# Projections in one fp32 pass, and the inverse sums of attention applied after probs @ values

**Trace summary.** One profiled execution on the slowest core, in us unless ns is written; L12 is line 12 of the kernel. 1 busy time (PEld: TensorE's weight loads), 2 busy tenths in 40 slices (PEclk: granted clock), 3 DMA queues, 4 the chain that ended last, 5 costly groups with the idle time before them and its releaser, 6 DMA issues.

```text
span 117.6 us, 2312 instructions; the slowest of 8 cores (116.8 to 117.7 us)
## 1 busy us (share of the span) xinstructions
PE 101.2 (86%) x811; PEld 85.2 (72%) x811; DVE 79.9 (68%) x201; ACT 73.2 (62%) x189; POOL 54.8 (47%) x51
## 2 busy tenths in 40 slices
PE   6948997579999587598899979987999999999980
PEld 6836997466968455355667959976889898999870
DVE  0319969988857999999986888999953334411260
ACT  5425459553798596588898659997356666522200
POOL 3403835903069596663350724999554444400000
PEclk9998599967999999999999999999999999999998
DMA  3999999999700979900000001955810000000004
GB/s 93 189 250 323 344 329 278 171 269 336 279 17 10 194 249 298 307 18 0 6 3 0 0 3 62 216 174 192 214 40 3 6 0 0 0 0 0 0 18 160
DMA packets 7789, 14.85 MB, mean 126 GB/s; under 512 B 994, under 2 KB 1250, under 8 KB 7650
## 3 DMA queue, kind: packets, MB, share of 16 engines
q1 hardware_dynamic: 7778, 14.71, 44.0%
HBM read 14.18 MB, written 0.52 MB: 125 GB/s over the span
## 4 chain that ended last, share of the span: by engine, by line
PE 57%; DVE 14%; ACT 13%; DMA 6%; issue 5%; SPq 1%; POOL 0%
PE psum L732 7%; PE psum L733 7%; PE psum L734 7%; DMA wk_raw<-wk 6%; PE psum L926 6%; PE psum L927 5%; PE psum L928 5%; ACT probs L370 4%; PE psum L837 3%; DVE probs_t L547 3%; DVE probs L558 3%; PE psum L782 2%; ACT w_fc_hi L405 2%; PE psum L788 2%; PE psum L785 2%
## 5 line engine op out<-in xcount | busy, mean ns | idle before, releaser
L312 POOL TENSOR_TENSOR w_proj_lo<-w_proj_raw,w_proj_hi 128x512 fp32r<-128x512 f32 x15 | 21.2, 1425 | 13.3 <-ACT w_proj_hi L405 13.3
L587 DVE TENSOR_TENSOR h_lo<-h,h_hi 128x256 fp32r<-128x256 f32 (+1 forms) x19 | 12.0, 637 | 17.4 <-ACT h_hi L416 15.7
L370 ACT ACTIVATE probs<-probs,negmax 128x256 f32<-128x256 f32 x32 | 15.9, 499 | 10.2 <-DVE negmax L540 10.0
L414 ACT ACTIVATE h<-psum,cols 128x256 f32<-128x256 f32 (+1 forms) x19 | 8.5, 446 | 15.6 <-PE psum L734 14.5
L733 PE MATMUL psum<-y_lo,w_fc_hi 128*128 128x256 f32 x52 | 14.7, 282 | 0.0
L732 PE MATMUL psum<-y_hi,w_fc_hi 128*128 128x256 f32 x52 | 14.6, 282 | 0.0
L734 PE MATMUL psum<-y_hi,w_fc_lo 128*128 128x256 f32 x52 | 14.5, 279 | 0.0
L300 POOL TENSOR_TENSOR probs<-probs,inv_sum 128x512 f32<-128x512 f32 x8 | 8.3, 1040 | 12.2 <-DVE inv_sum L552 12.2
L926 PE MATMUL psum<-w_proj_hi,h_hi 128*128 128x512 f32 x30 | 12.3, 410 | 1.3 <-DVE h_lo L587 1.2
L928 PE MATMUL psum<-w_proj_hi,h_lo 128*128 128x512 f32 x30 | 11.8, 394 | 0.0
L927 PE MATMUL psum<-w_proj_lo,h_hi 128*128 128x512 f32 x30 | 11.8, 393 | 0.0
(11 more groups left out here) (121 smaller groups left out, 247.2 us busy)
## 6 DMA issues: line engine op xcount, KB each, us to landing
w_fc_raw<-fc SPq DMA_DIRECT2D x16, 256.0 KB, 7.8
w_proj_raw<-proj SPq DMA_DIRECT2D x16, 256.0 KB, 6.6
wk_raw<-wk SPq DMA_DIRECT2D x4, 256.0 KB, 6.9
wq_raw<-wq SPq DMA_DIRECT2D x4, 256.0 KB, 7.7
wv_raw<-wv SPq DMA_DIRECT2D x4, 256.0 KB, 7.7
wc_raw<-wc SPq DMA_DIRECT2D x1, 1024.0 KB, 11.4
ctx_raw<-ctx_t SPq DMA_DIRECT2D x2, 256.0 KB, 4.4
res<-x SPq DMA_DIRECT2D x2, 256.0 KB, 7.0
```

The source lines that it names most:

```text
L312: pool.tensor_tensor(lo[:], raw[:], hi[:].bitcast(fp32), ALU.subtract).then_inc(s["tile_low_pool"], 1)
L370: act.activation(probs[:, u % 2, hh, :], probs[:, u % 2, hh, :], ACT.Exp, bias=negmax[:, u % 2, hh:hh + 1], scale=-1.0, accum_out=sums[:, ...
L587: dve.tensor_tensor(h_lo[:, i % 4, first:last], h32[:, n % 3, first:last], h_hi[:, i % 4, first:last].bitcast(fp32), ALU.subtract).then_in ...
```

**Starting point.**

| what | value |
|---|---|
| median of 3 runs | 119.43 us (119.16 to 119.61) |
| the profiled execution, its own time | 119.62 us |
| its span (slowest core; all cores 116.8 to 117.7) | 117.6 us |
| TensorE matmul busy | 101.2 us (86%) |
| VectorE, ScalarE, GpSimd busy | 79.9, 73.2, 54.8 us |
| exponential of a head (L370) | 499 ns, x32 |
| reading of a head's scores (L540) | 411 ns, x32 |
| copy of transposed probabilities, VectorE (L547) | 679 ns, x7 |
| granted TensorE clock of the core shown | 1.00 |

**Reference program.**

```python
x = layer_norm(hidden_states, ln1_w, ln1_b)
q = (x @ q_w + q_b)                       # split into 16 heads
k = (encoder_hidden_states @ k_w + k_b)
v = (encoder_hidden_states @ v_w + v_b)
scores = jnp.einsum('bhqd,bhkd->bhqk', q, k) * scale
scores = jnp.where(mask, scores, mask_value)
attn = jax.nn.softmax(scores, axis=-1)
out = jnp.einsum('bhqk,bhkd->bhqd', attn, v)
hidden = out @ cproj_w + cproj_b + hidden_states
y = layer_norm(hidden, ln2_w, ln2_b)
y = jax.nn.gelu(y @ fc_w + fc_b, approximate=True)
return hidden + (y @ proj_w + proj_b)
```

**Patch.** K, Q and V are no longer split: each is one pass of fp32 matmuls on the loaded weights, the loaded context and x as the layer norm leaves it. The probabilities are transposed as the exponentials leave them. GpSimd spreads the inverse sums of a unit over the 32 columns of each head (`inv_wide`), TensorE transposes that into the second 128 columns of the bank of probs @ values, ScalarE copies it to SBUF (`inv_t`) and VectorE multiplies the product in PSUM by it, before the high and low parts are made. The gelu is made for the high part first and then once more in place in PSUM, from which the low part is subtracted. The loads are reordered, twice as many weight tiles have a place of their own, and the orders of work on all engines are written anew. The diff is cut to its core.

```diff
--- before.py
+++ after.py
@@ -60,7 +60,7 @@
         STREAM.append(("proj", _i - PROJ_LAG))
 READY = 2 * EARLY
 
-OWN = 10
+OWN = 20
 
 
...
+        w_at = [at(4 * TILE) for _ in range(3)]
+        wk_sb, wq_sb = [sb(n, [P, G, KT, P], fp32, o) for n, o in zip(("wk_sb", "wq_sb"), w_at)]
+        wv_sb = sb("wv_sb", [P, KT, D], fp32, w_at[2])
         wc_hi, wc_lo, wc_raw, *_ = weight("wc", [P, KT, D])
         places = [(at(TILE), at(TILE)) for _ in range(OWN)]
-        for hi_at, lo_at in (wk_at, wq_at, wv_at):
-            places += [(hi_at + n * TILE, lo_at + n * TILE) for n in range(KT)]
+        for here in w_at:
+            places += [(here + 2 * n * TILE, here + (2 * n + 1) * TILE) for n in range(2)]
         FREED = len(places)
         places += places[:len(STREAM) - FREED]
...
             load_wk(0)
             load_ctx(1)
+            load_wk(1)
             load_x(0)
-            load_wk(1)
             load_x(1)
+            load_wk(2)
             sp.dma_start(cols[:, :], cols_in).then_inc(s["cols_loaded"], 16)
             sp.dma_start(mask_raw[0:1, :], mask).then_inc(s["mask_loaded"], 16)
-            load_wk(2)
             load_wk(3)
             load_wq(0)
+            for k in range(KT):
+                sp.dma_start(wv_sb[:, k], wv[k]).then_inc(wv_loaded[k], 16)
             load_wq(1)
-            for k in range(KT):
-                sp.dma_start(wv_raw[:, k], wv[k]).then_inc(wv_loaded[k], 16)
             load_wq(2)
...
+            def spread_inverse(u):
+
+                pool.wait_ge(s["sums_inverted"], u + 1)
+                need(pool, "pv_mm", u - 1)
+                pool.tensor_copy(inv_wide[:, u % 2], inv_sum[:, u % 2, :].rearrange("p (h o) -> p h o", o=1).to_broadcast([P, GH, HD])).then_inc(s["inv_spread"], 1)
 
             def wc_low(k):
...
                 pool.tensor_tensor(res[:, t, :], res[:, t, :], c_bias, ALU.add).then_inc(s["cb_added"], 1)
             wc_low(0)
-            normalise_probs(2)
             wc_low(1)
-            wc_low(2)
-            normalise_probs(3)
-            wc_low(3)
-            for u in range(4, UNITS):
-                if u < 6:
+            for u in range(2, UNITS):
+                spread_inverse(u)
+                if u < 4:
+                    wc_low(u)
+                elif u < 6:
                     tile_low(EARLY + u - 4)
-                normalise_probs(u)
 
...
+                act.wait_ge(s["pv_mm"], u + 1)
+                need(act, "att_scaled", u)
+                act.activation(inv_t[:, :], psum[:, PV_BANK[u], P:2 * P], ACT.Copy).then_inc(s["inv_copied"], 1)
+
             def attention_high(u):
                 t, g = unit(u)
-                act.wait_ge(s["pv_mm"], u + 1)
+                act.wait_ge(s["att_scaled"], u + 1)
                 act.activation(att_hi[:, t, g, :], psum[:, PV_BANK[u], 0:P], ACT.Identity,
                                bias=cols[:, VB + g:VB + g + 1]).then_inc(s["att_split_hi"], 1)
 
...
@@ -410,23 +388,9 @@
                 half = i // 4 % 2 * LQ
                 bank = psum[:, i % 4, half + first:half + last]
                 bias = cols[:, FCB + i:FCB + i + 1]
-                need(act, "h_split_lo", n - 2)
-                act.activation(h32[:, n % 3, first:last], bank, ACT.Gelu_apprx_tanh, bias=bias).then_inc(s["gelu_made"], 1)
                 need(act, "proj_mm", i - 3)
                 act.activation(h_hi[:, i % 4, first:last], bank, ACT.Gelu_apprx_tanh, bias=bias).then_inc(s["h_split_hi"], 1)
-
-            def ctx_high(n):
-                act.wait_ge(ctx_loaded[n], 16)
...
             act.wait_ge(s["cols_loaded"], 16)
             k_high(0)
-            wk_high(2)
             k_high(1)
-            wk_high(3)
-
+            k_high(2)
             act.wait_ge(s["x_tr"], 1)
             for k in range(2):
                 ins = act.activation(x_aff[:, k, :], psum[:, 0, k * LQ:(k + 1) * LQ], ACT.Identity,
                                      scale=cols[:, LN1W + k:LN1W + k + 1], bias=cols[:, LN1B + k:LN1B + k + 1])
             ins.then_inc(s["x_aff_act"], 1)
-            k_high(2)
-            act.wait_ge(s["x_aff_act"], 1)
-            act.activation(x_hi[:, 0:2, :], x_aff[:, 0:2, :], ACT.Copy).then_inc(s["x_hi_act"], 1)
-            wq_high(0)
-            wq_high(1)
             k_high(3)
-            wv_high(0)
-            wv_high(1)
             q_high(0)
-            wv_high(2)
-            wv_high(3)
+            exps(0, range(GH))
             q_high(1)
-            exps(0, range(GH))
-            wq_high(2)
             exps(1, range(GH))
             copy_probs_t(0, 0)
-            wq_high(3)
             q_high(2)
-            act.wait_ge(s["wc_loaded"], 16)
             for k in range(KT):
-                act.activation(wc_hi[:, k], wc_raw[:, k], ACT.Copy).then_inc(s["wc_split_hi"], 1)
+                wc_high(k)
             for u in range(1, UNITS - 1):
-                exps(u + 1, range(0, 2))
+                exps(u + 1, range(0, 3))
+                copy_inverse(u - 1)
+                exps(u + 1, range(3, GH))
+                attention_high(u - 1)
                 if u == 1:
                     q_high(3)
-                attention_high(u - 1)
-                exps(u + 1, range(2, GH))
+                if u == UNITS - 2:
+                    act.activation(act_scratch[:, :], ident[:, 0:1], ACT.Gelu_apprx_tanh)
                 copy_probs_t(u, 0)
                 if 2 <= u < 4:
                     tile_high(EARLY + u - 2)
             copy_probs_t(UNITS - 2, 1)
             copy_probs_t(UNITS - 1, 0)
-            act.activation(act_scratch[:, :], ident[:, 0:1], ACT.Gelu_apprx_tanh)
+            copy_inverse(UNITS - 2)
             attention_high(UNITS - 2)
+            affine_y(0)
+            copy_inverse(UNITS - 1)
             attention_high(UNITS - 1)
-            affine_y(0)
             for j in range(EARLY + 2, READY):
                 tile_high(j)
...
-            def normalise_probs(u):
-
-                dve.wait_ge(s["sums_inverted"], u * 2 + 1)
-                for hh in range(2):
...
+            def invert_sums(u):
+                dve.wait_ge(s["probs_made"], u * GH + GH)
+                need(dve, "inv_spread", u - 1)
+                dve.reciprocal(inv_sum[:, u % 2, :], sums[:, u % 2, :]).then_inc(s["sums_inverted"], 1)
+
+            def scale_attention(u):
+                bank = psum[:, PV_BANK[u], 0:P]
+                dve.wait_ge(s["inv_copied"], u + 1)
+                dve.tensor_tensor(bank, bank, inv_t[:, :], ALU.mult).then_inc(s["att_scaled"], 1)
 
             def attention_low(u):
...
@@ -581,11 +529,11 @@
 
             def h_low(n):
                 i, first, last = PIECES[n]
+                half = i // 4 % 2 * LQ
                 dve.wait_ge(s["gelu_made"], n + 1)
-                dve.wait_ge(s["h_split_hi"], n + 1)
                 need(dve, "proj_mm", i - 3)
-                dve.tensor_tensor(h_lo[:, i % 4, first:last], h32[:, n % 3, first:last], h_hi[:, i % 4, first:last].bitcast(fp32),
-                                  ALU.subtract).then_inc(s["h_split_lo"], 1)
+                dve.tensor_tensor(h_lo[:, i % 4, first:last], psum[:, i % 4, half + first:half + last],
+                                  h_hi[:, i % 4, first:last].bitcast(fp32), ALU.subtract).then_inc(s["h_split_lo"], 1)
 
...
+            for t in range(QT):
+                dve.wait_ge(x_loaded[t], 16)
+                layer_stats(t, "ln1")
+                layer_moments(t, "ln1")
+            for t in range(QT):
+                dve.wait_ge(s["ln1_rstd"], t + 1)
+                normalise(t, "x_normed")
+            dve.wait_ge(s["cols_loaded"], 16)
...
-            dve.wait_ge(s["cols_loaded"], 16)
-            k_low(0)
...
-            dve.wait_ge(s["x_aff_dve"], 1)
-            dve.tensor_copy(x_hi[:, 2:4, :], x_aff[:, 2:4, :]).then_inc(s["x_hi_dve"], 1)
-            subtract_high(x_lo[:, 2:4, :], x_aff[:, 2:4, :], x_hi[:, 2:4, :], "x_hi_dve", 1, "x_split_lo")
-            subtract_high(x_lo[:, 0:2, :], x_aff[:, 0:2, :], x_hi[:, 0:2, :], "x_hi_act", 1, "x_split_lo")
-            wq_low(0)
-            k_low(2)
             k_low(3)
             dve.wait_ge(s["mask_mm"], 1)
             dve.tensor_scalar(mask_row[:, :], psum[:, MASK_BANK, 0:LK], MASKED, -MASKED, ALU.mult, ALU.add).then_inc(s["mask_ready"], 1)
             q_low(0)
-            wv_low(2)
-            wv_low(3)
+            scores_out(0)
+            invert_sums(0)
+            copy_values(0)
             q_low(1)
-            scores_out(0)
-            invert_sums(0, 0)
-            invert_sums(0, 1)
-            normalise_probs(0)
-            wq_low(2)
-            copy_values(0)
             scores_out(1)
             copy_probs_t(0)
-            invert_sums(1, 0)
-            invert_sums(1, 1)
-            normalise_probs(1)
+            invert_sums(1)
             q_low(2)
             copy_values(1)
             for u in range(1, UNITS - 1):
                 scores_out(u + 1)
```

(127 more changed lines are left out.)

60 lines of the change are left out of this document (9 added, 51 removed).

**Forecast.** It took VectorE and ScalarE passing work to each other to pace the attention loop and TensorE to bound the MLP. Start 2.5 to 3 us, loop 1.5, tail nothing: 4.4 us gained, 115.0 us, range 112.4 to 117.6.

**Effect.** The edit saved 2.7% of the run time.

The kernel after takes 116.22 us (median of 4 runs, 115.95 to 116.30) against 119.52 us for the kernel before, measured beside it: a ratio of 0.973, 95% interval 0.970 to 0.976, or 3.3 us less.

What follows compares the result with a forecast made beforehand.

Steps and rivals of the forecast that it cites:

- The two terms put at nothing: End of attention (tail) and MLP: the forecast expected neither gain nor loss in either.
- The MLP stays bound by TensorE: MLP: TensorE remains the limit, and the gelu working in PSUM neither gains nor loses, 0 us.
- dearer on TensorE by about 4 us: Projections: single-pass fp32 K, Q and V together cost TensorE about 4 us more than three passes.
- the third unit's readings should come 2 to 3 us earlier: Start of attention: VectorE reads the third unit's scores 2 to 3 us earlier than before.
- scores 3 us earlier: Start: without operand splits, group 0's first scores come about 3 us earlier than at 21.96 us.
- 1 us for V and Q: Start: dearer V and Q, standing between the first scores, eat about 1 us of the lead.
- turns of 4.1 to 4.3 us: Attention loop: the new serial chain takes 4.1 to 4.3 us a unit against 4.54.
- every turn of before lasts 4.54 us: Attention loop before: the 4.54 us between two neighbouring units' starts was taken for the five units left.
- 0.75 us a unit: Attention loop: VectorE loses the normalisation of probabilities, put at 0.75 us a unit.
- the moved part of the output projection: End of attention: Project_c of group 3 leaves the tail, gaining 0.7 us.
- the longer chain: End of attention: the longer chain behind the last unit takes back the 0.7 us gained there.
- The strongest case for the other side: Attention loop: serial chain makes a unit 5 us, with dearer V and Q 120.5 us; chance of slower 0.04.

**Why the prediction held, and where its steps did not.**

The forecast was 115.0 us in a range of 112.4 to 117.6, and 116.22 us was measured: 3.3 us gained where 4.4 were expected. That it fell so near was in part luck. By the stages of the cores shown, the forecast had 2.5 to 3 us up to the third unit's reading, 1.5 in the five turns of the attention loop from there, nothing at the end of attention and nothing in the MLP. Measured were 1.48, 1.35, minus 1.89 and 2.31 us. The two terms put at nothing are the two largest errors, and they nearly cancel.

**Main cause.** The kernel is faster mainly because VectorE's subtractions of the low part of h no longer take both operands from SBUF beside GpSimd. The largest single gain, 2.3 us, comes from this in the MLP, where the forecast had none. With nothing changed but the gelu (high part first, second result in PSUM instead of SBUF) the kernel before takes 117.16 us (median of 117.05, 117.16 and 118.54) instead of 119.9 beside it, and the stretch from the second hidden add to the last add of the output 47.47 us instead of 49.74. With that edit alone taken back in the kernel after, the time is 118.7 to 119.2 us and the stretch 49.76. The failed step was "The MLP stays bound by TensorE; its gelu now works in PSUM and should neither gain nor lose". At the head of the MLP TensorE waited for VectorE's low parts of h, which took 0.9 to 1.5 us each instead of 0.3 to 0.4 while GpSimd subtracted from SBUF beside them. The waits were in the trace of the kernel before (1.2 us for `h_lo` by the view of the waits, 2.2 us counted from start to start of TensorE's products), and so was the sign of the cause: a mean of 739 ns for the 128x128 form of the subtraction, longer than the 588 ns of the form twice as large, against 424 ns for a 128x256 add with a PSUM operand. With GpSimd's subtractions in the MLP cut to the first columns and the second gelu in SBUF, the low parts took 0.28 and 0.43 us but for one that met another operation of GpSimd, the stretch 47.43 us, and the time was 116.0 us. The Trainium skill, page SBUF — State Buffer, section "Who interferes with whom", says that a VectorE instruction with two SBUF inputs contends with a GpSimd instruction that reads SBUF, and one with a single SBUF input does not, outside the modes that use both ports; these runs agree.

**The projections.** Expected: 2.5 to 3 us from unsplit K, Q and V, dearer on TensorE by about 4 us. A group of Q took 1.73 us instead of 1.41 and a half of V 3.45 us instead of 2.79 (twelve 512-column products, 0.23 us apart from 31.16 on in the timeline of before), as sized. The first scores came 3.2 us earlier. But of 4.89 us lead at the first reading 1.48 were left at the third unit and 2.37 at the fourth, on the cores shown; V and Q stand between the first units' scores. The step "the third unit's readings should come 2 to 3 us earlier" was too high for these two cores, but by the medians of all eight the lead at the third unit is 2.4 us, so it was near the mark. What was too high is the sum, which took 2.5 to 3 us although scores 3 us earlier less 1 us for V and Q make 2. Put on top of the gelu alone, with the attention still scaled ahead of the transposes, projections, loads, the early order of work and tile places gave 2.0 us (117.16 to 115.2); these were not taken apart. The Trainium skill, page FP8 and Floating Point Precision, section "TensorE Precision Notes", has true FP32 as four passes through the array; 0.433 us for a 256-column product against 0.117 us for a pass in fp32r, 3.7 times, is close to that.

**The loop.** Expected 1.5 us, from turns of 4.1 to 4.3 us instead of 4.54 in five units. From the third unit's reading to the eighth's, five turns, 1.35 us were gained on the cores shown (0.9 to 1.35 over the cores), close to the forecast, but not by its mechanism. The turn came out better than expected, 3.85 us; yet over the last four turns the gain is only 0.46 us. The step that failed is that every turn of before lasts 4.54 us. The last two lasted 3.50 and 3.28: VectorE's normalisation of two heads took 1.85 and 1.86 us in the two turns of 4.54, while GpSimd worked beside it, and 0.82 and 0.61 us in the last two, and the turns differ by as much as it does. The forecast gave it 0.75 us a unit, which is the part of it that lay on the chain. The other 0.89 us came in the turn from the third to the fourth unit (5.41 to 4.52 us), and hardly from the later scaling: with the scaling ahead of the transposes as before and only projections and gelu changed, that turn took 4.59 us. There the five turns took 20.47 us against 19.91 with the later scaling, which is thus worth about 0.55 us in the loop. VectorE in the kernel before:

```profile
46.90 1.86 DVE L558 TENSOR_SCALAR probs<-probs,inv_sum 128x256 f32<-128x256 f32 x2
...
54.94 0.61 DVE L558 TENSOR_SCALAR probs<-probs,inv_sum 128x256 f32<-128x256 f32 x2
```

and GpSimd there:

```profile
46.03 1.28 POOL L306 TENSOR_TENSOR wc_lo<-wc_raw,wc_hi 128x512 fp32r<-128x512 f32 x1
47.27 1.34 POOL L312 TENSOR_TENSOR w_proj_lo<-w_proj_raw,w_proj_hi 128x512 fp32r<-128x512 f32 x1
...
53.07 1.04 POOL L300 TENSOR_TENSOR probs<-probs,inv_sum 128x512 f32<-128x512 f32 x1 [1.23 <-DVE inv_sum L552]
```

At 46.90 GpSimd is at work, at 54.94 it has nothing. One more case is in the traces: the normalisation between the third and the fourth unit's readings took 1.73 us in the kernel before, beside GpSimd's work, and 0.61 us with the projections unsplit and the scaling as before, where GpSimd was idle then. That GpSimd is the cause here too is read from these rows and was not tried by itself. This instruction reads one tensor from SBUF, not two.

**The end of attention.** Expected: nothing, 0.7 us from the moved part of the output projection against the longer chain. Measured: 1.89 us lost. With the scaling kept and the old orders of work put back there the kernel takes 115.00 us and the stretch from the last unit's first reading to the second hidden add 9.39 us instead of 10.35; with the scaling ahead of the transposes and the old orders 8.49 us and 115.06 to 115.36 us. So half is the chain of inverse copy, product, high and low part, and half the new order, which puts the transpose of y ahead of the last probs @ values, an MLP product ahead of the last part of the output projection, and the function table (1.28 us) ahead of the last copies. Moving the table load alone gave 0.34 us of the stretch, since TensorE then waited 0.56 us for the normalised y instead, and the time stayed at 116.04 us.

**Taken together.** The gelu gave 2.3 us by its stage, the projections with loads, early orders and tile places 2.0 by the times, and the later scaling with its orders cost 1.0 by the times and 1.4 by the stages (0.5 gained in the loop, 1.9 lost behind it). That adds up to the 3.3 us within a few tenths; the kernel after was not run again beside the experiments. The strongest case for the other side, turns of 5 us, did not come: a turn was 3.85 us.

**What to carry to other kernels.**

Before judging an engine's work in a stage, compare the duration of one instruction shape at different times: where the same subtraction takes 0.4 and 1.5 us, look at what GpSimd does beside it, and give VectorE an operand from PSUM if the producer can leave it there. An instruction with one operand from SBUF was not safe in every case here: the normalisation (`tensor_scalar`) took 0.61 and 1.86 us. A turn of a loop is to be read for each unit and not from the two slowest. Work moved to the end of a chain (scaling after the product instead of before) cost nothing in the loop here, but it showed behind the last unit (0.9 us), and so did a product that is placed ahead of the one the next stage waits for (with the other orders there, 1.0 us).

**What was unexpected in the hardware.**

- A subtraction on VectorE of two SBUF operands, 128x256, takes 0.41 us alone and 1.50 us with GpSimd subtracting 128x512 tiles; with one operand in PSUM it took 0.42 us, with GpSimd at work (76.16 us) and without (107.71). GpSimd's own took 1.54 us each before (6.16 us for four) and 1.64 us after (9.82 us for six), so what VectorE gained GpSimd did not.
- A single operation of GpSimd is enough: with its subtractions of that stretch cut short, the one low part that met its 1.29 us bias add still took 1.12 us instead of 0.28.
- The function table's load took 1.28 us (56.27 us in the kernel after); it began 0.02 us behind the activation before it, and ScalarE went on 0.01 us behind it.
